# Mamba stage: the sum over channels and the accumulation of an older state change places in three states

**Trace summary.** How to read it: one execution, slowest core, us unless ns; L and a number is a source line. 1 busy time by engine, 2 the same in 40 slices (tenths; PEclk the granted TensorE clock), 3 DMA queues, 4 the chain that set the end, 5 groups by cost and what they waited for, 6 DMA issues and landing times. The chain is left out here.

```text
span 5731.4 us, 65583 instructions
## 1 busy us (share of the span) xinstructions
PE 4783.9 (83%) x21952; PEld 3192.2 (56%) x21952; DVE 3975.5 (69%) x6438; ACT 3146.1 (55%) x5768; POOL 2193.9 (38%) x1157
## 2 busy tenths in 40 slices
PE   5898986999677777777579999999958999989996
PEld 3666664777422222222256666667646666666664
DVE  6888884332488888888577777777737777777773
ACT  4545553444455656556356566556635656656654
POOL 0222121332366767667323333333322433333433
PEclk8999998999798999999799999999979999999998
DMA  1000001000000000000100000000010000000000
GB/s 50 26 29 29 29 23 72 19 0 0 14 8 15 11 15 15 12 14 15 58 4 16 16 12 12 16 12 12 12 40 4 19 20 20 16 23 20 16 19 23
DMA packets 32823, 112.38 MB, mean 20 GB/s; under 512 B 4816, under 2 KB 5776, under 8 KB 32144
## 3 DMA queue, kind: packets, MB, share of 16 engines
q1 hardware_dynamic: 32528, 108.71, 5.1%
HBM read 66.75 MB, written 41.94 MB: 19 GB/s over the span
## 5 line engine op out<-in xcount | busy, mean ns | idle before, releaser
L1241 POOL TENSOR_TENSOR mb_h<-mb_h,mb_crow 128x1024 f32<-128x1024 f32 x256 | 670.7, 2622 | 386.9 <-DVE mb_h L1181 386.9
L1810 DVE CUSTOM_DVE_ANT_0 tr_work<-tr_ps,tr_mask 128x256 f32<-128x256 f32 (+1 forms) x1024 | 337.8, 386 | 512.2 <-issue 511.8
L1671 ACT ACTIVATE tr_work<-tr_work,tr_nmax 128x256 f32<-128x256 f32 (+1 forms) x1024 | 480.7, 471 | 347.4 <-DVE tr_nmax L1810 345.9
L2008 POOL TENSOR_TENSOR tr_work<-tr_work 128x512 f32<-128x512 f32 x256 | 327.9, 1303 | 723.8 <-DVE tr_work L1839 723.8
L1181 DVE TENSOR_TENSOR_SCAN mb_h<-mb_abar,mb_ps 128x1024 f32<-128x1024 f32 x256 | 585.3, 2286 | 15.4 <-issue 2.8
L954 PE MATMUL mb_ps<-mb_h,mb_ident 128*128 128x512 f32 x1024 | 549.8, 665 | 0.8 <-POOL mb_h L1241 0.8
L565 POOL TENSOR_TENSOR rw_k2l<-rw_k2f,rw_k2h 128x1024 fp32r<-128x1024 f32 x64 | 168.3, 2630 | 735.9 <-ACT rw_k2h L354 735.9
L942 PE MATMUL mb_ps<-mb_rows,mb_pick 96*128 96x512 bf16 x512 | 162.6, 401 | 322.9 <-DVE mb_ps L1174 316.4
L1951 POOL TENSOR_TENSOR tr_hidl<-tr_work,tr_hidh 128x512 fp32r<-128x512 f32 x192 | 246.2, 1296 | 433.9 <-ACT tr_hidh L1700 429.2
L1470 PE MATMUL tr_ps<-tr_ident,tr_work 128*128 128x128 f32 x1792 | 254.9, 284 | 117.4 <-DVE tr_work L1904 117.0
L1904 DVE TENSOR_SCALAR tr_work<-tr_work,tr_rinv 128x256 f32<-128x256 f32 (+1 forms) x1024 | 338.3, 394 | 9.0
(11 more groups left out here) (283 smaller groups left out, 12268.0 us busy)
## 6 DMA issues: line engine op xcount, KB each, us to landing
rw_xin<-x_dram SPq DMA_DIRECT2D x16, 512.0 KB, 3.4
rw_xo<-x_dram SPq DMA_DIRECT2D x16, 512.0 KB, 3.5
x_rw<-rw_xo SPq DMA_DIRECT2D x16, 512.0 KB, 2.6
X<-x_rw SPq DMA_DIRECT2D x16, 512.0 KB, 3.2
x_mid<-X SPq DMA_DIRECT2D x16, 512.0 KB, 2.7
z_mid<-mb_z SPq DMA_DIRECT2D x16, 512.0 KB, 2.6
tr_zin<-z_mid SPq DMA_DIRECT2D x16, 512.0 KB, 3.3
z_next<-tr_zf SPq DMA_DIRECT2D x16, 512.0 KB, 3.1
```

The costliest lines, as they stand in the source:

```text
L1241: nc.gpsimd.tensor_tensor(hst[st % DEEP][:], hst[st % DEEP][:], crow[st % ROWS][:].unsqueeze(1).broadcast_to([P, CH, T]), ALU.mult).then_i ...
L1671: last = nc.scalar.activation(prob[:, n, first:], prob[:, n, first:], ACT.Exp, scale=-1.0, bias=nmax[:, n:n + 1], accum_out=rsum[:, n:n + 1])
L1810: nc.vector.tensor_tensor_reduce(prob[:, n, first:], both_banks[:, n, first:], mask[:, first:], -1.0, 3.0e38, ALU.add, ALU.min, nmax[:, n: ...
L2008: last = nc.gpsimd.tensor_tensor(dst[:, :, e], dst[:, :, e], src[:, :, 1 - e], ALU.add)
```

**Starting point.**

- time, median of 3 runs: 5735.9 us (5728.79 to 5737.86)
- profiled execution, its own time: 5733.31 us
- its span in the trace: 5731.4 us
- TensorE busy: 4783.9 us (83%)
- VectorE busy: 3975.5 us (69%)
- ScalarE busy: 3146.1 us (55%)
- GpSimd busy: 2193.9 us (38%)

**Reference program.**

```python
x_dbl = u @ W_x.T
delta_r, Bm, Cm = jnp.split(x_dbl, [DT_RANK, DT_RANK + D_STATE], axis=-1)
delta = jax.nn.softplus(delta_r @ W_dt.T + b_dt)
A = -jnp.exp(log_A)
A_bar = jnp.exp(delta[..., None] * A)
b_el = delta[..., None] * Bm[:, :, None, :] * u[..., None]
...
_, h = jax.lax.associative_scan(combine, (A_bar, b_el), axis=1)
y = jnp.einsum('bldn,bln->bld', h, Cm)
return y + u * D_param
...
x = x + _layernorm(_L1_attn_ref(_layernorm(x, axis=-1), ...), axis=-1)
```

**Modification.** In states 0, 3 (LAG) and 11 TensorE issues the sum over channels first and the accumulation of the older state behind it; in all other states the accumulation stays ahead.

```diff
@@ -1006,16 +1006,21 @@
                     if live(n) and st == N - 1:
                         pe.wait_ge(G["part3"], nth(i, n))
                         spread_both(i, n, 0)
-                    if live(l) and st < LAG:
+                    sums_first = st in (0, LAG, 11)
+                    if live(l) and st < LAG and not sums_first:
                         accumulate(i, l, N - LAG + st)
-                    if live(b) and st >= LAG:
-                        if st == LAG and live(l):
-                            pe.wait_ge(G["y"], nth(i, l))
+                    if live(b) and st >= LAG and not sums_first:
                         accumulate(i, b, st - LAG)
                     if live(n):
                         prepare(i, n, st, live(l))
                     if live(l):
                         finish(i, l, st, live(n))
+                    if live(l) and st < LAG and sums_first:
+                        accumulate(i, l, N - LAG + st)
+                    if live(b) and st >= LAG and sums_first:
+                        if st == LAG and live(l):
+                            pe.wait_ge(G["y"], nth(i, l))
+                        accumulate(i, b, st - LAG)
```

**Estimate beforehand.** VectorE was taken to set the pace of the Mamba stage; swaps saving 14 x 1.9 + 15 x 1.7 + 15 x 2.1, about 83 us, gave 5653 us, range 5634 to 5682.

**Outcome.** Run time went down by 1.5%.

The changed kernel takes 5646.91 us (median of 4 runs, 5645.99 to 5654.73) beside 5735.43 us for the kernel before: 88.5 us less, a ratio of 0.9849 (95% interval 0.9837 to 0.9862). The forecast was 5653 us.

The account below looks back on a forecast made before the run.

Parts of the forecast that it names:

- VectorE bounds the stage, so its idle time is the price: Mamba stage: VectorE sets the pace; 131.1 us idle ahead of three mean subtractions, and all time won reaches the end.
- The accumulation moved back costs nothing: States 0, 3, 11: it runs during VectorE's subtraction and next input, about 2.4 us; its lateness holds no scan.
- The strongest way to slower: States 0 and 11, 29 cases: low-clock late accumulations delay spreading and next input; about 45 us more, 5781 us; slower 0.02.
- State 3, 15 x 1.7 us = 25.5: Sum first in state 3: done about 1714.4 instead of 1716.13, winning 1.7 of 1.81 us idle in 15 cases.
- State 0, 14 x 1.9 us = 26: Sum first in state 0: takes the accumulation's place and 3.44 us, winning 1.9 of 3.63 us idle in 14 cases.
- State 11, 15 x 2.1 us = 31.4: Sum first in state 11: done about 1749.9 instead of 1751.97, winning 2.1 of 2.51 us idle in 15 cases.

**Why the prediction was right, and where two terms were off.**

The main cause: in three of the 16 states VectorE, which sets the pace of the Mamba stage, waited for a sum over channels that TensorE issued behind an accumulation of four matmuls that no engine was waiting for. With the sum first, VectorE's idle time ahead of the three subtractions fell from 131.1 to 42.7 us, by 88.4 us, and the kernel by 88.5 us (5735.4 to 5646.9). With four matmuls put back ahead of the release, by forming each sum twice, the idle time was 137.0 us and the kernel took 5741.3 us. The accumulation in front had not waited for anything itself: in the kernel before its first matmul followed the spreading matmuls (those that copy the rows of B and C to all partitions) without idle time in all 44 cases, so its price was its own four matmuls and not a wait for GpSimd's product.

- **VectorE bounds the stage, so its idle time is the price.** Right: the idle time that went is the time that went, and nothing clear of the noise took it back: the last scan came 90.4 us earlier and the end 87.2 us, while the four executions of the changed kernel differ by 9 us. GpSimd's wait for scans in the stage fell from 386.9 to 297.1 us; it had room.
- **The accumulation moved back costs nothing.** Right. In the kernel that formed each sum twice the accumulation was as late or later, and the time was that of before within its interval.
- **The strongest way to slower, late accumulations that hold back the spreading.** It did not show: VectorE's waits for the spreading matmuls, 1.4 us in the stage before, do not stand among its waits after.
- **State 3, 15 x 1.7 us = 25.5.** Right: 25.0 us (29.8 to 4.8). In 14 of these 15 cases TensorE ran at the higher level in both kernels (granted clock 1.00), and the time from the start of the spreading to the subtraction went from 4.08 to 2.36 us or from 4.24 to 2.52 us, 1.72 us each. The fifteenth met a low stretch in the changed kernel and kept 1.56 us of its wait.
- **State 0, 14 x 1.9 us = 26.** Too small: 35.4 us (54.4 to 19.0). The step that failed is "the sum would take that place and those 3.44 us, since the granted clock is low there": in half of the cases it was no longer low. From the start of the spreading to the subtraction it took 5.87 to 5.90 us in 13 of the 14 cases before; after, 2.47 to 2.48 us in 7, 4.08 to 4.17 us in 5 and 3.81 to 3.89 us in 2. Where a low stretch fell wholly into this time in both kernels (mean granted clock 0.71 before, 0.59 after) the swap is worth 5.89 - 4.17 = 1.72 us, and where the clock stayed at 1.00 in both 4.20 - 2.48 = 1.72 us. That makes 14 x 1.72 = 24.1 us for the place; the other 11.3 us came because a low stretch met 13 of the 14 cases before and 7 after.
- **State 11, 15 x 2.1 us = 31.4.** A little too large: 28.0 us (46.9 to 18.9). One sequence had been read, and it was one where the low clock made VectorE wait 2.51 us; in two other sequences the wait was 0.81 us and in one 1.81 us, and more than the wait cannot be won.

So the mechanism held, the clock aside, and the total of 83 us against 88.5 was close in part by luck: the term of state 0 was 9 us too small, that of state 11 was 3 us too large. The clock's part is shown by the kernels with one swap each: with state 3 alone swapped the untouched state 11 lost 17.0 us of its idle time, with state 11 alone swapped the untouched state 0 lost 17.1 us. Why the clock falls at one place and not at another is open. TensorE had waited 2.41 us ahead of the spreading in state 0 of one sequence before, and 2.40 us in the same sequence after; the clock fell in the first and not in the second (0.71 and 1.00 from the spreading to the subtraction), so this wait alone does not decide it. No kernel tried to steer it.

**What to carry to other kernels.**

Look in an engine's program for work that nobody waits for yet, standing ahead of work that the pacing engine waits for; if the pacing engine's own wait shows it, swapping the two gives the time of the work in front, here 1.72 us for four matmuls in 44 cases, and here the late work cost nothing that showed. The Trainium skill, page "TensorE: Matmul & The Clock Gate", in "The mechanism" of Part 3, says that matmuls start and end strictly in program order, so that only the program can put one first. The trace agrees: in state 0 of one sequence the sum's matmuls began at 1698.79 us behind the accumulation's at 1695.56 us, and with the order changed at 1688.60 us ahead of the accumulation's at 1690.32 us. Read several repetitions before a wait is priced: where the granted clock changes between them, one sequence can mislead (the state-11 wait before was 2.51 us in the one that was read and 0.81 us in two others), and gains of single edits measured one by one need not add up.

**What the runs showed of the hardware that was not expected.**

An edit that shortens one state moves the places where TensorE's granted clock falls, and so changes states that it does not touch. Swapping state 3 alone saved 45.9 us, though VectorE's whole idle time in state 3 had been 29.8 us; in state 11 of one sequence, untouched, the accumulation and the sum took 1.88 us each at a granted clock of 1.00, where they had taken 3.21 and 2.30 us at 0.71. The executions of one kernel can differ with it too: with state 0 alone swapped they spread over 19 us, from 5683.73 us at a mean granted clock of 0.951 to 5702.79 us at 0.944. That the clock is what spreads them is not shown.
